# The last sum layer adds x to each chunk and stores it, with no stage of its own for the last residual and for the range flags

## The chip, the cores and the metric

One Trainium2 chip, of which the kernel uses 1 core. The metric is the device time of one execution in microseconds (us), lower is better. Three runs of the kernel before took 1791.92 to 1794.75 us, with a median of 1793.38 us.

## The reference

A network of four graph layers over N = 3125 nodes of D = 128 features and E = 53125 directed edges (25000 random pairs in both directions and a loop on each node, sorted by destination). Each of the four adds its result to a running x; each works on h = relu(layernorm(x)):

```python
h = jnp.maximum(_layernorm(x, axis=-1), 0.0)
x = x + _L0_gnn_ref(h, edge_attr_128, edge_index, ...)   # attention over edges
h = jnp.maximum(_layernorm(x, axis=-1), 0.0)
x = x + _L1_gnn_ref(h, edge_index, ...)                  # three attention layers
h = jnp.maximum(_layernorm(x, axis=-1), 0.0)
x = x + _L2_gnn_ref(h, edge_index, ...)                  # one local attention
h = jnp.maximum(_layernorm(x, axis=-1), 0.0)
x = x + _L3_gnn_ref(h, edge_index, ...)                  # three sum layers
return x
```

The change concerns the last of them, the three sum layers, and the last addition:

```python
for l in range(3):
    agg = jax.ops.segment_sum(h[src], dst, num_segments=n)
    z = h + agg
    z = z @ W1[l] + b1[l]
    z = (z - bn_mean[l]) * jax.lax.rsqrt(bn_var[l] + BN_EPS) * gamma[l] + beta[l]
    z = jax.nn.relu(z)
    h = jax.nn.relu(z @ W2[l] + b2[l])
```

## The kernel before, in words

**Stages.** The program is a row of stages. In a stage each engine has its own instruction list; at its end all engines meet, semaphores are cleared and they meet once more (`end_stage`, L71 to L75, and the block's own meeting). No instruction of a stage starts before the last of the one ahead is done, and a stage that stores waits for its stores to land before it ends. The order is: edge attention (`edges`), the graph attention layers (`gat_layers`), residual r1, local attention, residual r2, the sum layers (`gin`), residual r3, `too_wide`, and then the branch at L2400.

**Nodes.** The nodes lie in NB = 25 blocks of P = 128; node 128 b + p is on partition p in block b. A chunk is GB = 5 blocks (CHUNK = 640 nodes), so there are NG = 5 chunks. Block 24, the last, holds only REST = 53 real nodes. The features of all nodes, h, are the tile hN, 128 partitions x 3200 fp32 (1600 KB). The running x lies in DRAM between the stages (x_dram, x_dram2, x_dram3).

**`gin`, the sum layers (L2182 to L2362).** h is kept as a sum of three bf16 parts. The inputs of layer 0 and layer 2 lie in `i_first`, those of layer 1 in the memory of hN itself (`in_hN`, chunks 0 to 2) and in `i_extra` (chunks 3 and 4). A layer goes through its five output chunks in ORDER = 4, 0, 1, 2, 3; n = 5 l + i counts them over all three layers, 0 to 14. For each, TensorE runs 150 matmuls (25 blocks x 3 parts x 2 halves of the 640 columns) of the parts of h against the adjacency counts (L2268, `aggregate`), 128 x 320 or, in chunk 4, 128 x 245 in the second half. Then VectorE copies the sums out of PSUM (L2349, or L2351 and L2352 in chunk 4), TensorE multiplies by W1 (L2242, `first_product`), ScalarE scales and applies relu (L2298), TensorE multiplies by W2 (L2250, `second_product`), and VectorE adds b2 (L2354) into the tile `rest`, which is the same memory as `z`. In layers 0 and 1 ScalarE and VectorE split relu(rest) into three parts for the next layer (L2305 to L2309, L2360, L2362). In layer 2 ScalarE writes relu(rest) into hN as fp32 (L2302). PSUM has two sets of banks for the aggregates, and the two products of chunk n - 1 are issued from inside the aggregate of chunk n (after its blocks 2 and 6), so that TensorE has matmuls while the other engines work on chunk n - 1. Only the last chunk, n = 14, has its products after the last aggregate. SyncE only issues nine small loads at the stage's start and then waits for the end of the stage.

**Residual r3 (`residual` with no target, L1158 to L1196).** SyncE loads x_dram3 into the tile r_x, 1600 KB, in one transfer. VectorE waits for it and adds hN in one instruction (L1193). Then SyncE stores the 24 full blocks to the output, 1536 KB, and ScalarE's queue stores the 53 rows of the last block, 26.5 KB (L1181). SyncE waits for both (semaphore x_out at 32).

**`too_wide` (L2377 to L2383).** Two tiny VectorE instructions make an integer flag out of four numbers (`ranges`) that the attention stages left: whether some logits spread too widely for the fast way. The branch at L2400 reads the flag; if it were set, all layers would be computed again in a safer way. With these inputs it is not set.

Of the kernel before, what the change touches and what calls it, by code (L numbers as in the profile page):

```python
# [26 lines left out]
N = 3125  # L27
E = 53125
D = 128
P = 128  # L30
# [28 lines left out]
def build(nc, T, out):  # L59

    ctx = ExitStack()
    with ctx:
# [1089 lines left out]
        def residual(tag, hN, source, target=None, loops=None):  # L1152


            last = target is None
            with ExitStack() as s:
# [8 lines left out]
                with nc.Block() as block:  # L1165
                    @block.sync
                    def _(sp):
                        sp.dma_start(xN[:, :, :], node_view(source)).then_inc(x_in, 16)
                        sp.wait_ge(x_new, 1)
                        if last:  # L1170
                            sp.dma_start(out[0:FULL * P, :].rearrange("(b p) d -> p b d", p=P), xN[:, 0:FULL, :]).then_inc(x_out, 16)
                            sp.wait_ge(x_out, 32)
                        else:
                            sp.dma_start(node_view(target), xN[:, :, :]).then_inc(x_out, 16)
                            sp.wait_ge(x_out, 16)

                    @block.scalar
                    def _(act):
                        if last:
                            act.wait_ge(x_new, 1)  # L1180
                            nc.scalar.dma_start(out[FULL * P:N, :], xN[0:REST, FULL, :]).then_inc(x_out, 16)  # L1181
                        else:
                            square_and_root(act, hN, vN, st, norm)

                    @block.vector
                    def _(dve):
                        if loops is not None:
                            v = flat[:, 0:(NB - 1) * own_block].rearrange("p (b n) -> p b n", n=own_block)[:, :, 0:P]
                            nc.vector.tensor_tensor(v, v, identb[:, :].unsqueeze(1).broadcast_to([P, NB - 1, P]), loops)
                            v = flat[:, (NB - 1) * own_block:NB * NP]  # L1190
                            nc.vector.tensor_tensor(v, v, identb[:, :], loops)
# [3 lines left out]
                        if not last:  # L1195
                            layernorm_relu(step, dve, xN, hN, vN, st, norm, None)  # L1196
# [985 lines left out]
        def gin(hN):  # L2182
# [12 lines left out]
            with ExitStack() as s:  # L2195
# [15 lines left out]
                names = ("in", "cols_t", "cols_c", "sd", "sd_d", "rows", "h_split", "sum", "part", "left", "h_next", "h_out", "agg", "z_ready", "m1", "m1_act", "bn")  # L2211
# [243 lines left out]
```

## Time and profile before

| | |
|---|---|
| median of 3 runs | 1793.38 us (1791.92 to 1794.75) |
| the profiled execution's own time | 1792.61 us |
| its span (first to last instruction) | 1790.8 us |
| around the span | 1.8 us |
| TensorE matmul busy | 1525.0 us, 85% of the span |
| VectorE busy | 1084.3 us, 61% |
| ScalarE busy | 468.7 us, 26% |
| GpSimd busy | 451.9 us, 25% |
| mean granted TensorE clock | 0.924 of full speed |

Times in the profile are us from the start of the span. PE is TensorE, PEld its weight loads, DVE VectorE, ACT ScalarE, POOL GpSimd and SP SyncE; a q behind the name (SPq, PEq) is that engine's sequencer, which issues transfers and waits. L1193 is line 1193 of the kernel. A name such as `r_x<-x_dram` is what an instruction writes and what it reads. Idle time in square brackets is the time for which the engine stood still before an instruction, and what released it.

### The profile page before, as it was taken

The numbers are of one execution on the slowest core, as the hardware profiler recorded it, in microseconds if no ns is written. First come the engines' busy times: TensorE is split into PE (matmuls) and PEld (weight loads), VectorE is DVE, ScalarE is ACT, GpSimd is POOL, SyncE is SP. The second block draws the span as 40 slices with busy tenths as digits, with TensorE's granted clock in tenths as the row PEclk, the third lists the DMA queues.
The fourth block names the chain that finished last, engine by engine and source line by source line (L and its number), as shares of the span: only waits on it lengthen the run. The fifth ranks groups of instructions, "written<-read, shape, count | busy, mean of one in ns | idle before, by whom it ended". The sixth has DMA issues, their size and how long they took to land. (4 is left out here: it accounts for less than half of the span.)

```text
span 1790.8 us, 31649 instructions
## 1 busy us (share of the span) xinstructions
PE 1525.0 (85%) x11033; PEld 1215.7 (68%) x11033; DVE 1084.3 (61%) x2747; ACT 468.7 (26%) x1104; POOL 451.9 (25%) x470
## 2 busy tenths in 40 slices
PE   3699999999999647999799889942999199999993
PEld 3466666666666446999699889941666177777772
DVE  8588888888888656787677678866222731111101
ACT  3144444434443215000201020004666101111100
POOL 5577777777777410000000000000000000000000
PEclk9699999999999757999899989975999599999997
DMA  7644444444444130000000000020000300000002
GB/s 266 153 117 122 122 122 122 123 122 118 119 115 120 42 90 26 1 1 1 4 1 1 1 3 1 1 74 3 0 0 0 87 1 0 1 1 0 1 0 73
DMA packets 86926, 96.58 MB, mean 54 GB/s; under 512 B 15397, under 2 KB 77334, under 8 KB 86406
## 3 DMA queue, kind: packets, MB, share of 16 engines
q1 hardware_dynamic: 72474, 66.67, 12.4%
q0 software_dynamic: 13344, 27.57, 6.6%
q8 instruction: 75, 1.23, 0.3%
q10 hardware_dynamic: 972, 0.62, 0.1%
q14 instruction: 61, 0.50, 0.1%
HBM read 75.97 MB, written 11.46 MB: 49 GB/s over the span
## 5 line engine op out<-in xcount | busy, mean ns | idle before, releaser
L388 POOL DMA_INDIRECT e_q<-q_table,src_i x417 | 420.5, 1008 | 160.4 <-issue 145.7
L1646 DVE SCALAR_TENSOR_TENSOR g_acc<-g_acc,g_al,counts 128x640 f32<-128x640 f32 x375 | 324.9, 882 | 97.8 <-PE g_ps L1718 86.6
L1718 PE MATMUL g_ps<-g_val,g_acc 128*128 128x129 f32 x2500 | 285.8, 277 | 4.0 <-ACT g_val L1596 1.9
L1718 PEld LDWEIGHTS g_ps<-g_val,g_acc 128*128 128x128 f32 x2500 | 283.9, 194 | 4.7 <-ACT g_val L1596 4.3
L2268 PE MATMUL i_pZ<-counts,i_first 128*128 (+1 forms) x1500 | 205.0, 298 | 0.4 <-DVE i_cols L2326 0.3
L833 PE MATMUL e_pC<-e_koh,e_loh 128*128 128x448 bf16 x834 | 177.8, 337 | 22.9 <-DVE e_koh L628 20.5
L2268 PEld LDWEIGHTS i_pZ<-counts,i_first 128*128 128x128 bf16 x1500 | 147.7, 99 | 55.4 <-issue 1.5
L628 DVE TENSOR_SCALAR e_koh<-e_iota,e_key 128x800 bf16<-128x800 f16 x417 | 171.3, 437 | 0.2 <-PE e_pC L833 0.2
L651 DVE CUSTOM_DVE_ANT_0 e_z<-e_z,e_a,e_lin 128x128 f32<-128x128 f32 x417 | 125.1, 347 | 67.5 <-ACT e_z L489 67.5
L833 PEld LDWEIGHTS e_pC<-e_koh,e_loh 128*128 128x128 bf16 x834 | 75.4, 98 | 121.1 <-DVE e_koh L628 44.1
L478 ACT ACTIVATE e_found<-e_pC 128x448 bf16<-128x448 f32 (+1 forms) x278 | 124.7, 502 | 101.9 <-PE e_pC L833 101.9
L1718 PE MATMUL g_ps<-hN,g_acc 128*128 128x129 f32 x1250 | 143.6, 277 | 2.1 <-DVE g_acc L1646 1.9
L1718 PEld LDWEIGHTS g_ps<-hN,g_acc 128*128 128x128 f32 x1250 | 142.3, 194 | 2.5 <-ACT hN L1596 2.1
L810 PE MATMUL e_pZ<-e_q,ident 128*128 128x387 f32 x278 | 129.0, 546 | 14.9 <-DMA e_q<-q_table,src_i 14.2
L2056 PE MATMUL l_pO<-l_space,l_turn 128*128 128x387 bf16 x625 | 126.4, 333 | 12.1 <-ACT l_turn L1988 11.6
L847 PE MATMUL e_pZ<-e_kwin,e_doh 32*128 32x129 f32 x834 | 130.8, 289 | 0.0
L844 PEld LDWEIGHTS e_pZ<-e_w,e_eT 128*128 128x128 f32 x834 | 111.0, 194 | 20.8 <-issue 8.3
L844 PE MATMUL e_pZ<-e_w,e_eT 128*128 128x129 f32 x834 | 117.4, 277 | 7.2 <-DMA e_kwin<-k_table 7.2
L847 PEld LDWEIGHTS e_pZ<-e_kwin,e_doh 32*128 32x128 f32 x834 | 104.0, 187 | 17.1 <-issue 0.5
L2349 DVE COPY i_z<-i_pZ 128x640 f32<-128x640 f32 x12 | 9.9, 824 | 140.1 <-PE i_pZ L2268 140.1
L1941 POOL MEMSET l_turn<- 128x128 f32 x1 | 0.2, 204 | 357.4 <-POOLq L74 357.4
L2056 PEld LDWEIGHTS l_pO<-l_space,l_turn 128*128 128x128 bf16 x625 | 56.3, 99 | 41.0 <-ACT l_turn L1988 11.8
(330 smaller groups left out, 1616.9 us busy)
## 6 DMA issues: line engine op xcount, KB each, us to landing
e_eT<-in_edge_T SPq DMA_DIRECT2D x139, 192.0 KB
counts<-counts SPq DMA_DIRECT2D x3, 2400.0 KB, 16.4
e_drow<-in_dst_jp SPq DMA_DIRECT2D x139, 48.0 KB
e_q<-q_table,src_i POOLq DMA_INDIRECT x417
x_dram<-r_x SPq DMA_DIRECT2D x2, 1600.0 KB
e_kwin<-k_table SPq DMA_DIRECT2D x139, 16.1 KB
k_table<-counts SPq DMA_DIRECT2D x5, 322.5 KB, 8.0
hN<-v_table SPq DMA_DIRECT2D x5, 320.0 KB, 5.8
```

The costliest lines, as they stand in the source:

```text
L388: nc.gpsimd.indirect_dma_start(out=q_rows[:, g % RING, k, :], out_offset=None, in_=table, in_offset=bass.IndirectOffsetOnAxis(ap=ids[:, g, ...
L478: ins = nc.scalar.activation(found[:, g % 2, b0 * WIN:b1 * WIN], pC[:, o:o + (b1 - b0) * WIN], ACT.Copy)
L628: nc.vector.tensor_scalar(key_oh[:, n % KS, :], iota[:, :], key[:, g, k:k + 1], None, ALU.is_equal).then_inc(S["key_ready"], 1)
L651: ins = nc.vector.tensor_tensor_reduce(out=v, in0=v, in1=a_row[:, :], scale=1.0, scalar=linear[:, g % 2, k:k + 1], op0=ALU.mult, op1=ALU.a ...
L810: nc.tensor.matmul(pZ[g % 2][:, 0:XW], ident[:, :], q_rows[:, g % RING, :, :].rearrange("p t d -> p (t d)"), start=False, stop=True, skip_ ...
L833: ins = nc.tensor.matmul(pC[:, o:o + (b1 - b0) * WIN], lo_oh[:, g % 2, k, :], key_oh[:, n % KS, b0 * WIN:b1 * WIN], start=(k == 0), stop=( ...
L844: nc.tensor.matmul(pZ[g % 2][:, k * XD:(k + 1) * XD], eT[:, g % EDGE_RING, k * P:(k + 1) * P], weT, start=(k == 0), stop=False, skip_group ...
L847: ins = nc.tensor.matmul(pZ[g % 2][:, k * XD:(k + 1) * XD], dst_oh[quad(g % QUAD), g // QUAD % 2, k, :], k_win[quad(g % QUAD), g // QUAD % ...
L1646: nc.vector.scalar_tensor_tensor(ring[:, n % SLOT, :], r[:, c % 2, :], C[:, b:b + 1], counts[:, b, c * CHUNK:(c + 1) * CHUNK], ALU.max, AL ...
L1718: ins = nc.tensor.matmul(pO[c % 2][:, at(k, WD):at(k, WD) + WD], ring[:, n % SLOT, k * P:(k + 1) * P], val[:, b, :], start=(b == 0 and k i ...
L2056: ins = nc.tensor.matmul(pO[:, par * 512:par * 512 + 3 * WD], turn[:, g % 3, k * P:(k + 1) * P], parts[:, g * GB + k, :, :].rearrange("p t ...
L2268: ins = nc.tensor.matmul(pZ[par][:, h * 512:h * 512 + w_h], group(l, b // GB)[:, b % GB, t, :], counts[:, b, at:at + w_h] if short else co ...
```

## The change

`gin` is given the DRAM table of x. Once layer 1's last aggregate is done (semaphore `agg` at 10), nothing reads hN's memory any more, and SyncE loads x there (1600 KB, named `x` now). In layer 2 ScalarE's relu into hN is gone; instead VectorE computes x = max(rest, 0) + x for the chunk with one SCALAR_TENSOR_TENSOR right behind its addition of b2. SyncE stores each chunk as it becomes ready: 256 KB for the four full blocks of chunk 4, then 320 KB each for chunks 0 to 3. ScalarE's queue stores the 53 rows after the first of them. SyncE waits for all six at the end. The two flag instructions move into VectorE's list in `gin`, ahead of layer 0's chunks. The stages r3 and `too_wide` are gone, with their ends. (The way that is taken when the flag is set is changed alike.) What is left of `residual` for r1 and r2 is the same as before.

```diff
@@ -1149,10 +1149,9 @@
 
             return sync, gpsimd, vector, scalar, tensor
 
-        def residual(tag, hN, source, target=None, loops=None):
-
-
-            last = target is None
+        def residual(tag, hN, source, target, loops):
+
+
             with ExitStack() as s:
                 xN = sb(s, f"{tag}_x", [P, NB, D], fp32)
                 vN = sb(s, f"{tag}_v", [P, NB, D], fp32)
@@ -1167,33 +1166,23 @@
                     def _(sp):
                         sp.dma_start(xN[:, :, :], node_view(source)).then_inc(x_in, 16)
                         sp.wait_ge(x_new, 1)
-                        if last:
-                            sp.dma_start(out[0:FULL * P, :].rearrange("(b p) d -> p b d", p=P), xN[:, 0:FULL, :]).then_inc(x_out, 16)
-                            sp.wait_ge(x_out, 32)
-                        else:
-                            sp.dma_start(node_view(target), xN[:, :, :]).then_inc(x_out, 16)
-                            sp.wait_ge(x_out, 16)
+                        sp.dma_start(node_view(target), xN[:, :, :]).then_inc(x_out, 16)
+                        sp.wait_ge(x_out, 16)
 
                     @block.scalar
                     def _(act):
-                        if last:
-                            act.wait_ge(x_new, 1)
-                            nc.scalar.dma_start(out[FULL * P:N, :], xN[0:REST, FULL, :]).then_inc(x_out, 16)
-                        else:
-                            square_and_root(act, hN, vN, st, norm)
+                        square_and_root(act, hN, vN, st, norm)
 
                     @block.vector
                     def _(dve):
-                        if loops is not None:
-                            v = flat[:, 0:(NB - 1) * own_block].rearrange("p (b n) -> p b n", n=own_block)[:, :, 0:P]
-                            nc.vector.tensor_tensor(v, v, identb[:, :].unsqueeze(1).broadcast_to([P, NB - 1, P]), loops)
-                            v = flat[:, (NB - 1) * own_block:NB * NP]
-                            nc.vector.tensor_tensor(v, v, identb[:, :], loops)
+                        v = flat[:, 0:(NB - 1) * own_block].rearrange("p (b n) -> p b n", n=own_block)[:, :, 0:P]
+                        nc.vector.tensor_tensor(v, v, identb[:, :].unsqueeze(1).broadcast_to([P, NB - 1, P]), loops)
+                        v = flat[:, (NB - 1) * own_block:NB * NP]
+                        nc.vector.tensor_tensor(v, v, identb[:, :], loops)
                         dve.wait_ge(x_in, 16)
                         nc.vector.tensor_tensor(xN[:, :, :], xN[:, :, :], hN[:, :, :], ALU.add).then_inc(x_new, 1)
                         dve.wait_ge(x_new, 1)
-                        if not last:
-                            layernorm_relu(step, dve, xN, hN, vN, st, norm, None)
+                        layernorm_relu(step, dve, xN, hN, vN, st, norm, None)
 
 
         def norm_again(tag, hN, source):
@@ -2179,7 +2168,7 @@
                             ins.then_inc(S["p_used"], 1)
 
 
-        def gin(hN):
+        def gin(hN, source):
 
 
 
@@ -2208,7 +2197,10 @@
                 pZ = [pb(s, f"i_pZ{k}", [P, 1024]) for k in range(2)]
                 pM = pb(s, "i_pM", [P, 1024])
                 pT = pb(s, "i_pT", [P, 1024])
-                names = ("in", "cols_t", "cols_c", "sd", "sd_d", "rows", "h_split", "sum", "part", "left", "h_next", "h_out", "agg", "z_ready", "m1", "m1_act", "bn")
+
+                x = hN[:, :, :]
+                x_in = sem("i_x_in")
+                names = ("x_new", "x_out", "in", "cols_t", "cols_c", "sd", "sd_d", "rows", "h_split", "sum", "part", "left", "h_next", "agg", "z_ready", "m1", "m1_act", "bn")
                 S = {n: sem(f"i_{n}") for n in names}
                 step = Chain("i_dve", nc.vector)
 
@@ -2230,6 +2222,14 @@
                         sp.dma_start(w[:, :, 0, :], T["L3_gnn_W1"].rearrange("l i o -> i l o")).then_inc(S["in"], 16)
                         sp.dma_start(w[:, :, 1, :], T["L3_gnn_W2"].rearrange("l i o -> i l o")).then_inc(S["in"], 16)
                         sp.dma_start(b2_rows, T["L3_gnn_b2"].unsqueeze(0).broadcast_to([P, L, D])).then_inc(S["in"], 16)
+                        sp.wait_ge(S["agg"], (L - 1) * NG)
+                        sp.wait_ge(S["h_split"], NG)
+                        sp.dma_start(x, node_view(source)).then_inc(x_in, 16)
+                        for i, c in enumerate(ORDER):
+                            n = min(GB, FULL - c * GB)
+                            sp.wait_ge(S["x_new"], i + 1)
+                            sp.dma_start(out[c * CHUNK:c * CHUNK + n * P, :].rearrange("(b p) d -> p b d", p=P), x[:, c * GB:c * GB + n, :]).then_inc(S["x_out"], 16)
+                        sp.wait_ge(S["x_out"], 16 * (NG + 1))
 
                     @block.tensor
                     def _(pe):
@@ -2299,7 +2299,9 @@
                                                      scale=cols[:, GAMMA][:, l:l + 1]).then_inc(S["m1_act"], 1)
                                 act.wait_ge(S["sum"], n + 2)
                                 if l == L - 1:
-                                    nc.scalar.activation(hN[:, c * GB:(c + 1) * GB, :], rest, ACT.Relu).then_inc(S["h_out"], 1)
+                                    if c == NG - 1:
+                                        act.wait_ge(S["x_new"], 1)
+                                        nc.scalar.dma_start(out[FULL * P:N, :], x[0:REST, FULL, :]).then_inc(S["x_out"], 16)
                                     continue
                                 o = group(l + 1, c)
                                 nc.scalar.activation(o[:, :, 0, :], rest, ACT.Relu).then_inc(S["part"], 1)
@@ -2337,14 +2339,16 @@
                         step(nc.vector.tensor_tensor(cols[:, B1], cols[:, B1], cols[:, GAMMA], ALU.mult))
                         nc.vector.tensor_tensor(cols[:, BETA], cols[:, BETA], cols[:, B1], ALU.add).then_inc(S["bn"], 1)
                         dve.wait_ge(S["h_split"], NG)
+                        step(nc.vector.tensor_reduce(ranges[:, 4:5], ranges[:, 0:4], AX.X, ALU.max))
+                        step(nc.vector.tensor_copy(flag[:, :], ranges[:, 4:5]))
                         for l in range(L):
                             for i, c in enumerate(ORDER):
                                 n = l * NG + i
                                 dve.wait_ge(S["agg"], n + 1)
+                                if n:
+                                    dve.wait_ge(S["h_next"], min(n, (L - 1) * NG))
                                 if l == L - 1 and i:
-                                    dve.wait_ge(S["h_out"], i)
-                                elif n:
-                                    dve.wait_ge(S["h_next"], n)
+                                    dve.wait_ge(S["x_new"], i)
                                 if i:
                                     nc.vector.tensor_copy(z[:, :].rearrange("p (h n) -> p h n", h=2), halves(pZ[n % 2])).then_inc(S["z_ready"], 1)
                                 else:
@@ -2354,6 +2358,11 @@
                                 nc.vector.tensor_tensor(rest, pT[:, 0:CHUNK].rearrange("p (b d) -> p b d", b=GB),
                                                         b2_rows[:, l, :].unsqueeze(1).broadcast_to([P, GB, D]), ALU.add).then_inc(S["sum"], 1)
                                 if l == L - 1:
+                                    dve.wait_ge(S["sum"], n + 2)
+                                    if i == 0:
+                                        dve.wait_ge(x_in, 16)
+                                    v = x[:, c * GB:(c + 1) * GB, :]
+                                    nc.vector.scalar_tensor_tensor(v, rest, 0.0, v, ALU.max, ALU.add).then_inc(S["x_new"], 1)
                                     continue
                                 o = group(l + 1, c)
                                 dve.wait_ge(S["part"], 2 * n + 1)
@@ -2373,15 +2382,6 @@
         hbuf = sb(ctx, "hN", [P, NB * (D + 1)], fp32)
         hN = hbuf[:, 0:NP].rearrange("p (b d) -> p b d", b=NB)
 
-
-        def too_wide():
-            step = Chain("w_dve", nc.vector)
-            with nc.Block() as block:
-                @block.vector
-                def _(dve):
-                    step(nc.vector.tensor_reduce(ranges[:, 4:5], ranges[:, 0:4], AX.X, ALU.max))
-                    step(nc.vector.tensor_copy(flag[:, :], ranges[:, 4:5]))
-
         gat_layers(hbuf, False, src_i, dst_i, tiles, flag)
         end_stage()
         residual("r1", hN, x_dram, x_dram2, loops=ALU.subtract)
@@ -2390,11 +2390,7 @@
         end_stage()
         residual("r2", hN, x_dram2, x_dram3, loops=ALU.add)
         end_stage()
-        gin(hN)
-        end_stage()
-        residual("r3", hN, x_dram3)
-        end_stage()
-        too_wide()
+        gin(hN, x_dram3)
         end_stage()
 
         with nc.If(nc.values_load(flag[0:1, 0:1], min_val=0, max_val=1) > 0):
@@ -2410,9 +2406,7 @@
             end_stage()
             residual("q2", hN, x_dram2, x_dram3, loops=ALU.add)
             end_stage()
-            gin(hN)
-            end_stage()
-            residual("q3", hN, x_dram3)
+            gin(hN, x_dram3)
             end_stage()
```

## Rows read from the trace of the kernel before

**Rows 1.** The page's first line.

```profile
span 1790.8 us, 31649 instructions
```

**Rows 2.** Timeline of the span's end: start us, us, engine, line, operation.

```profile
1762.70 0.82 DVE L2354 TENSOR_TENSOR i_z<-i_pT,scores 128x640 f32<-128x640 f32 x1 [3.79 <-PE i_pT L2250]
1763.56 0.74 ACT L2302 ACTIVATE hN<-i_z 128x640 f32<-128x640 f32 x1 [2.33 <-DVE i_z L2354]
1765.13 0.71 SPq L1168 DMA_DIRECT2D r_x<-x_dram  x1
1772.97 3.49 DVE L1193 TENSOR_TENSOR r_x<-r_x,hN 128x3200 f32<-128x3200 f32 x1 [9.44 <-DMA r_x<-x_dram]
1776.49 0.38 SPq L1171 DMA_DIRECT2D out_x<-r_x  x1
1776.49 0.25 ACTq L1181 DMA_DIRECT2D out_x<-r_x  x1
1785.22 0.16 DVE L2382 TENSOR_REDUCE ranges<-ranges 128x1 f32<-128x4 f32 x1 [8.76 <-PEq L74]
1785.41 0.15 DVE L2383 CAST many<-ranges 128x1 int32<-128x1 f32 x1
```

**Rows 3.** Waits of SyncE's queue, 1560 to 1791: total us, times, longest.

```profile
SPq L1165 <- DMA out_x<-r_x: 7.5, 1, 7.5
```

**Rows 4.** Windows: length, busy us (instructions) by engine, granted clock, DMA share, GB/s.

```profile
1781.00:1782.00 1.00, 0.00 (x0) 0.00 (x0) 0.00 (x0) 0.00 (x0) 0.00 (x0) 0.50 1.02 290
...
1783.00:1784.00 1.00, 0.00 (x0) 0.00 (x0) 0.00 (x0) 0.00 (x0) 0.00 (x0) 0.50 0.07 22
```

**Rows 5.** Timeline around the first chunk of the last sum layer.

```profile
1647.56 0.83 DVE L2349 COPY i_z<-i_pZ 128x640 f32<-128x640 f32 x1 [10.59 <-PE i_pZ L2268]
...
1675.72 0.82 DVE L2354 TENSOR_TENSOR i_z<-i_pT,scores 128x640 f32<-128x640 f32 x1 [7.08 <-PE i_pT L2250]
1676.58 0.74 ACT L2302 ACTIVATE hN<-i_z 128x640 f32<-128x640 f32 x1 [4.35 <-DVE i_z L2354]
1690.39 0.82 DVE L2349 COPY i_z<-i_pZ 128x640 f32<-128x640 f32 x1 [13.84 <-PE i_pZ L2268]
...
1693.91 0.88 ACT L2298 ACTIVATE i_t<-i_pM,i_cols 128x640 f32<-128x640 f32 x1 [16.60 <-PE i_pM L2242]
```

**Rows 6.** Groups by line and shape, 1531 to 1791: busy us, mean ns | idle us.

```profile
L2360 DVE SCALAR_TENSOR_TENSOR i_z<-i_z,i_first 128x640 f32<-128x640 f32 x5 | 4.1, 825 | 4.0 <-ACT i_first L2305 4.0
```

**Rows 7.** The tile x_dram: the five 320 KB stores of an earlier stage (L1367).

```profile
L1367 SPq DMA_DIRECT2D x_dram<-g_acc x5: 359/360/881, 665.1 to 680.1; - x5
...
DMA to landing us min/median/max: 2.3/2.4/4.5
```

**Rows 8.** SyncE's waits from 640 to 720: the last of those five stores.

```profile
SPq L1356 <- DMA x_dram<-g_acc: 2.0, 1, 2.0
```

**Rows 9.** Timeline of VectorE at the start of the sum layers.

```profile
1444.03 0.16 DVE L2338 TENSOR_TENSOR i_cols<-i_cols 128x3 f32<-128x3 f32 x1
1446.84 0.49 DVE L2351 COPY i_z<-i_pZ 128x320 f32<-128x320 f32 x1 [2.64 <-PE i_pZ L2268]
```

**Rows 10.** Windows: edge stage, start of the sum layers, a program fetch.

```profile
200.00:240.00 40.00, 38.98 (x230) 26.91 (x229) 36.03 (x133) 16.04 (x46) 30.73 (x31) 1.00 0.46 124
...
1428.00:1430.00 2.00, 2.00 (x10) 1.30 (x9) 1.93 (x3) 0.00 (x0) 0.00 (x0) 0.50 0.00 0
1430.00:1434.00 4.00, 4.00 (x33) 3.10 (x31) 3.83 (x6) 0.00 (x0) 0.00 (x0) 0.91 0.00 0
...
1656.00:1657.00 1.00, 1.00 (x10) 0.82 (x9) 0.56 (x1) 0.41 (x1) 0.00 (x0) 1.00 0.06 16
```

**Rows 11.** TensorE by shape, 1425 to 1430 and 1434 to 1440.

```profile
L2268 PE MATMUL i_pZ<-counts,i_first 128*128 128x320 bf16 x9 | 4.2, 470 | 0.3 <-DVE i_cols L2326 0.3
...
L2268 PE MATMUL i_pZ<-counts,i_first 128*128 128x320 bf16 x26 | 6.3, 299 | 0.0
```

**Rows 12.** Window of a program fetch behind the last stage.

```profile
1787.80:1788.20 0.40, 0.00 (x0) 0.00 (x0) 0.00 (x0) 0.00 (x0) 0.00 (x0) 0.50 0.19 61
```

**Rows 13.** The page's chain of work that ended last, in order of time.

```profile
1785.22 0.17 DVE ranges L2382
```

## The prediction

> **What bounds the kernel now.** The stages run one behind the other, so the change is worth what its own stretch of the span is worth. I read the page's head first: the span is 1790.8 us [rows 1], and the execution took 1792.61 us, so 1.8 us lie around it. The chain of waits on the page is of no help here: it ends in the first of the two flag instructions at 1785.22 [rows 13] and finds no releaser ahead of it, since a stage's end is no semaphore that it can follow. So I read the timeline of the last 28 us [rows 2], and followed what each entry waits for.
>
> From VectorE's last addition of b2 (starts 1762.70, ends 1763.52) everything is one thread of work with nothing beside it [rows 2]:
> - ScalarE's relu into hN, done at 1764.30: 0.78 us
> - end of stage, until SyncE issues the load of x at 1765.13: 0.83
> - the load of x, until VectorE starts at 1772.97: 7.84
> - the addition of 3200 elements a partition, until both stores are issued at 1776.49: 3.52
> - the stores. SyncE's issue took 0.38 us and it then waited 7.5 us [rows 3], so they had landed at 1784.37: 7.88
> - end of stage, until the flag instruction at 1785.22: 0.85
> - the two flag instructions, done at 1785.56: 0.34
> - the program's tail (end of stage, reading the flag, branch), until 1790.80: 5.24
>
> The eight terms make 27.28 us. Ahead of them TensorE sets the pace of the sum layers: it is busy all the time around chunk n = 10, while VectorE waits 13.84 us for the aggregate of the next chunk and ScalarE 16.60 us for its product [rows 5].
>
> **What the change takes out.** The relu as a step of its own (0.78), one end of stage (0.83), the load (7.84), the large addition (3.52), the large stores (7.88), the second end of stage (0.85) and the flag's place at the end (0.34): 22.04 us. The tail stays, as there is still an end of stage, a flag to read and a branch over the same code.
>
> **What it puts on the path.** Only what belongs to the last chunk, n = 14, lies behind the addition of b2 at 1763.52.
>
> First, the SCALAR_TENSOR_TENSOR over 128x640. The same operation in the same loop takes 825 ns with one bf16 input [rows 6]. Here both inputs are fp32. The cheapest neighbour is the large addition, 3.49 us for 3200 elements [rows 2] or 0.70 us for 640; I take 0.82, since ADD, COPY and SCALAR_TENSOR_TENSOR all stand at 0.82 for 640 elements in this loop. With 0.03 us for the wait on the instruction ahead of it and 0.03 until SyncE issues (3.49 us from 1772.97 end at 1776.46, the store is issued at 1776.49 [rows 2]), that is 0.88 us.
>
> Second, the last store, 320 KB. The nearest rows are five stores of 320 KB from SyncE into DRAM in an earlier stage: 2.3 to 4.5 us from issue to landing, median 2.4 [rows 7]. For the last of those SyncE's own wait was 2.0 us behind an issue of 0.36 [rows 7, 8], so 2.36 us in all; that is exactly this case, a last store with nothing behind it. The old output store would say more: 7.88 us for 1536 KB. It ran at 290 GB/s, all engines busy, but in its last microsecond only 22 GB/s moved, at a DMA share of 0.07, which is one engine of sixteen [rows 4]. That is ScalarE's 26.5 KB store of 53 rows, which took 1.2 us at this rate and kept SyncE waiting. After the change that store is issued at about 1677.4, long before the end. So I take 2.36 us; the bounds are 2.3 and 4.5.
>
> The Trainium skill has two rules on this. "DMA: Bandwidth & Descriptors", section on why a DMA increments its semaphore by 16, says that a transfer is spread over the largest number of engines up to 16 that divides its slowest dimension; 53 is a prime, so one engine, and by that rule too the small store is what ended last: the trace agrees, with its share of 0.07. The same page gives in its section on the two cost components about 2.0 us for setup and completion, beside the bytes. An estimate from it would be 2.0 + 1.1 = 3.1 us for the last store instead of 2.36, and a time 0.8 us longer than mine; the row at 2.36 us speaks against it.
>
> The path is now 0.88 + 2.36 + 5.24 = 8.48 us instead of 27.28. The saving is **18.8 us**.
>
> **What is moved beside other work.**
> - The load of x. SyncE's wait (`agg` at 10) ends with the aggregate that VectorE copies at 1647.56 [rows 5]. Its other semaphore was full long before, and SyncE has nothing else to do. With the 7.84 us of the old load, x is there at 1655.4. The first use is behind VectorE's addition at 1675.72 + 0.82 = 1676.54 [rows 5]: 21.1 us of slack. Without that cover it would cost up to 7.8 us, and VectorE's copy of the next chunk would be late next.
> - The five new VectorE instructions, 0.85 us each. The first runs from about 1676.57 to 1677.4 and the next thing VectorE does is at 1690.39 [rows 5]: 13.0 us of slack. Chunks 11 to 13 repeat this; the fifth was counted above. Uncovered, four would cost 3.4 us.
> - ScalarE waits on the first of them with its small store, until 1677.4, plus 0.25 us of issue [rows 2]. Behind it in its queue is the scaling of chunk 11 at 1693.91 [rows 5]: 16 us of slack. Its five relus (0.74 us each) fall away.
> - The first four stores, 256 and 320 KB. SyncE waits for each chunk in turn, 19 to 23 us apart, and a store needs 2.4 to 4.5 us [rows 7]. Nothing is queued behind them but the next store.
> - The flag. Two small instructions, 0.37 us, stand between 1444.19 and VectorE's next work at 1446.84, which waits 2.64 us for TensorE [rows 9]. Cost nothing; uncovered it would be 0.37 us.
> - What TensorE loses from 1600 KB going into SBUF beside it. The trace has no large transfer beside these matmuls, so I bound it. Below: nothing, as in the edge stage, where TensorE was busy 38.98 of 40 us at full clock with 124 GB/s moving [rows 10]. Above: it stands still for the whole load, 7.8 us, for instance because a fetch of program code queues behind the load. I take zero: a fetch is seen at 1656, 16 GB/s over one microsecond with TensorE busy throughout [rows 10], and by then the load has landed.
>
> **How the sum is placed.** 1792.61 - 18.8 = 1773.8 us for the profiled execution. The median of the runs is 0.77 us above that execution, so I forecast 1793.38 - 18.8 = **1774.6 us**. A difference under 0.2% (3.6 us) is about what a measurement of this kernel can't tell from no change.
>
> **Rivals.**
> - *The end is dearer than counted.* The store into the output is slow to land by itself, not because of the 53 rows. Then it costs what the old one did besides its bytes: 1536 KB at 290 GB/s would be 5.4 us, so 2.5 us fixed, plus 1.1 for 320 KB: 3.6 us, and 1775.8 us in all. With the slowest of the five neighbours, 4.5 us [rows 7], 1776.7. For it: these are the only stores into that tensor. Against: the share of 0.07 in the last microsecond [rows 4]. By the page's fixed cost of the Trainium skill it would be 1775.4, as worked out above.
> - *The load holds TensorE up.* It stands for 7.8 us at 1648, and then starts at half clock. At the stage's start, after a long pause, the clock was 0.50 until 1430 and 0.91 on average over the next 4 us [rows 10], so about 4.9 us at half pace. At half clock 18 matmuls took 4.18 us (0.232 each), at full clock 52 took 6.0 (0.115) [rows 11] (one of the two shapes stands there for each); 4.9 us at half pace lose 2.5 us. The time would be 1774.6 + 7.8 + 2.5 = 1784.9. Against it: the edge stage, and the slack of the fetches [rows 10].
> - *Slower: the transfers cost TensorE its clock.* If the load and the stores beside layer 2 leave gaps in TensorE's work such that the granted clock stays at 0.5 through the layer, its 750 matmuls take 0.117 us more each: 88 us, against 18.8 saved, 1862 us. It decides at 22.4 / 0.117 = 191 matmuls at half clock, one and a quarter of the five chunks. For it: the clock is seen at 0.5 whenever TensorE has paused long. Against: only idle stretches show that, and the edge stage holds full clock with far more traffic than 1.5 MB over 100 us [rows 10].
> - *The saving is larger.* The tail's 5.24 us hold the last fetches of program code (61 GB/s over 0.4 us at 1787.8 [rows 12]). With less code ahead of the branch they may come at another moment. I can't see by how much; 1 to 3 us either way, so 1771.6 at the low end.
>
> **Chances.** The sum as made, within 1773 to 1776.9 (this holds the dearer store): 0.78, of which the dearer store 0.13. A shorter tail, 1770.5 to 1773: 0.08. Load or longer tail in the way, 1777 to 1786: 0.10. The clock, slower: 0.03. Elsewhere (a stretch ahead of the change moves, though its instructions are the same): 0.01. The range 1770.5 to 1780 holds the first two and half of the third, a little over 0.9; I keep it that wide because the tail and the traffic beside TensorE are not in the trace. Faster 0.96, same 0.01, slower 0.03.
>
> **What would show it.** In the profile after: the addition of b2 of chunk 14 still at 1762.7; a SCALAR_TENSOR_TENSOR x<-z of 0.82 us five times; x's load issued near 1647.6, no VectorE wait for it; TensorE without a gap and at clock 1.00 from 1648 to 1758; a last store issued at 1764.4 with a SyncE wait of 2.0 us; and a span of about 1772.0. It would be wrong if the addition of chunk 14 came later than 1763 (then TensorE was disturbed), if SyncE's last wait were over 4 us, or if more than 6 us lay behind it.

## The result

The changed kernel takes 1775.62 us (median of 4 runs, 1775.01 to 1777.71) against 1794.07 us (4 runs, 1791.92 to 1795.41) for the kernel before: 18.45 us less, a ratio of 0.99 with a 95% interval of 0.9887 to 0.9912. The forecast was 1774.6 us, or 18.8 us less.

The profiled execution took 1777.71 us, the slowest of the four. Its page begins:

```profile
span 1776.1 us, 31606 instructions
```

Its span is only 14.7 us shorter than the 1790.8 us before [rows 1]. So the first thing to explain is the 4 us that this one execution did not save. The timeline of the last chunk, n = 14, from the copy of its aggregate to the last store:

```profile
1761.35 0.82 DVE L2353 COPY i_z<-i_pZ 128x640 f32<-128x640 f32 x1 [12.99 <-PE i_pZ L2268]
...
1763.66 0.88 ACT L2298 ACTIVATE i_t<-i_pM,i_cols 128x640 f32<-128x640 f32 x1 [20.42 <-PE i_pM L2242]
...
1764.59 2.28 PE L2250 MATMUL i_pT<-i_w,i_t 128*128 128x128 f32 x10 [1.02 <-ACT i_t L2298]
1766.91 0.82 DVE L2358 TENSOR_TENSOR i_z<-i_pT,scores 128x640 f32<-128x640 f32 x1 [4.74 <-PE i_pT L2250]
1767.77 0.82 DVE L2365 SCALAR_TENSOR_TENSOR hN<-i_z,hN 128x640 f32<-128x640 f32 x1
1768.62 0.37 SPq L2231 DMA_DIRECT2D out_x<-hN  x1
```

SyncE's waits in the changed kernel's trace, from 1560 on (total us, times, longest):

```profile
SPq L2227 <- PE i_pZ L2268: 204.6, 1, 204.6
SPq L2231 <- DVE hN L2365: 115.5, 5, 29.1
SPq L2217 <- DMA out_x<-hN: 2.0, 1, 2.0
```

The copies that this is measured against are the one of chunk 14 in the trace before and the one of chunk 9 in the changed kernel's:

```profile
1758.09 0.82 DVE L2349 COPY i_z<-i_pZ 128x640 f32<-128x640 f32 x1 [13.85 <-PE i_pZ L2268]
```

```profile
1650.82 0.83 DVE L2353 COPY i_z<-i_pZ 128x640 f32<-128x640 f32 x1 [10.59 <-PE i_pZ L2268]
```

Two things are to be seen. First, the copy at 1761.35 is 3.26 us later than the one at 1758.09 in the trace before, and it is late already when the last sum layer begins: the copy of chunk 9 stands at 1650.82 here, at 1647.56 before [rows 5]. Both distances are 110.53 us, so layer 2 itself takes what it took. Second, the ten matmuls of the last product take 2.28 us; before they took 1.38 us. In the timeline before, VectorE's addition of b2 starts 4.61 us after the copy (1762.70 [rows 2] less 1758.09), here 5.56. The windows of the changed kernel's trace name the cause (granted clock behind the five busy times):

```profile
1764.40:1764.80 0.40, 0.21 (x1) 0.21 (x2) 0.00 (x0) 0.14 (x1) 0.00 (x0) 1.00 0.00 0
1764.80:1765.20 0.40, 0.40 (x4) 0.40 (x4) 0.00 (x0) 0.00 (x0) 0.00 (x0) 0.60 0.00 0
1765.20:1765.60 0.40, 0.40 (x4) 0.40 (x3) 0.00 (x0) 0.00 (x0) 0.00 (x0) 0.50 0.00 0
```

TensorE's clock fell from 2.4 to 1.2 GHz about 0.3 us into that product, after an aggregate that kept it fully busy and two pauses of about 1 us each. Behind the last SCALAR_TENSOR_TENSOR all goes as forecast, to within 0.2 us.

### The profile page after: what moved, and what is told of

It is laid out like the page before. It is cut to its first block and busy times, and to the rows that moved or that the text cites. A ratio compares the mean times of both kernels' runs of the same rounds, so it can differ in the third digit from the quotient of the medians.

```text
span 1776.1 us, 31606 instructions
## 1 busy us (share of the span) xinstructions
PE 1527.8 (86%) x11033; PEld 1217.6 (69%) x11033; DVE 1086.7 (61%) x2751; ACT 465.3 (26%) x1099; POOL 452.0 (25%) x470
```

## The experiments

Since the arrival at the sum layers scatters, as the runs below show, a part's price is read as a distance within one trace: from the start of the copy of the last aggregate (chunk 14) to the end of the span. Before: 1790.8 - 1758.09 = 32.71 us. The changed kernel's first profile: 1776.1 - 1761.35 = 14.75. The column "product" is the distance from that copy to the addition of b2. A span and a wait are given to 0.1 us, so a distance to the end is no more exact than that.

| kernel | copy of chunk 14 | span | copy to end | product | SyncE's last wait |
|---|---|---|---|---|---|
| before | 1758.09 | 1790.8 | 32.71 | 4.61 | 7.5 |
| changed | 1761.35 | 1776.1 | 14.75 | 5.56 | 2.0 |
| e1, changed again | 1760.80 | 1774.6 | 13.80 | 4.67 | 2.0 |
| e2, one store | 1756.48 | 1774.7 | 18.22 | 5.50 | 5.6 |
| e10, the same again | 1759.38 | 1776.9 | 17.52 | 4.67 | 5.6 |
| e3, flags' own stage | 1765.75 | 1780.5 | 14.75 | 4.66 | 2.0 |
| e4, x late | 1768.16 | 1781.8 | 13.64 | 4.67 | 2.0 |
| e5, traffic | 1765.88 | 1779.7 | 13.82 | 4.67 | 2.0 |
| e6, last chunk split | 1761.66 | 1773.7 | 12.04 | - | 1.6 |
| e7, 53 rows last | 1762.02 | 1776.7 | 14.68 | 4.66 | 3.0 |
| e8, before without 53 rows | 1761.04 | 1793.3 | 32.26 | 4.62 | 6.5 |

**e1: the changed kernel again.** No edit.

> The changed kernel, unaltered, once more. The forecast's sum says 18.8 us less than the kernel before. Theory A (the 3.3 us by which the profiled execution reached the sum layers late, and the 1.0 us that its last products took longer, belong to that execution and not to the change): the median is again 18.2 to 19.0 us under the kernel before, layer 2 takes as long as before (113.8 us from the copy of chunk 9 at L2353 to the end of the addition of b2 of chunk 14... 110.53 us between the copies of chunk 9 and of chunk 14), and the late arrival has another size this time. Theory B (the change itself moves the stages ahead of it): the arrival at the sum layers is again about 3.3 us later than 1418.8, and the time is 15 us under the kernel before.

(The 113.8 us in it is a slip of the pen; the distance that was compared is the 110.53 us that stands behind it.) Measured: 1776.40 us (5 runs, 1772.23 to 1782.13) against 1796.69 for the kernel before on that chip, ratio 0.9888 (0.9868 to 0.9907). That is 20.3 us less, more than the 18.2 to 19.0 that theory A named and far more than the 15 of theory B; the interval runs from 16.7 to 23.7 us. The first load of the sum layers was issued at 1421.48; 1418.84 in the trace before, 1422.08 in the changed kernel's first. In this one trace the arrival is 2.6 us later than before, close to the 3.3 us of theory B, so e1 alone does not decide. All twelve profiles together do: three are of the kernel before or versions of it (1418.84; 1421.84 in e8, 1420.16 in e9), nine of the changed path, and it lies between 1417.2 (e2) and 1426.5 (e3 and e5), although all the instructions ahead of it are the same. Most of it is there already when the edge stage is over: its successor's first store of x (line 1367 before, 1356 after) is issued at 665.1 in the trace before, at 668.5 in the changed kernel's, at 663.5 in e2 and 672.0 in e5. So theory A holds for the late arrival: it is scatter that any version shows, most of it from the edge stage. A shift by the change of 1 or 2 us inside that scatter is not excluded. From chunk 9 to 14 it is 110.53 us again, and the product takes 4.67 us at full clock. The distance to the end is 13.80 us, 18.91 less than before, where 18.8 was forecast. The timeline:

```profile
1765.47 0.82 DVE L2358 TENSOR_TENSOR i_z<-i_pT,scores 128x640 f32<-128x640 f32 x1 [3.84 <-PE i_pT L2250]
1766.33 0.82 DVE L2365 SCALAR_TENSOR_TENSOR hN<-i_z,hN 128x640 f32<-128x640 f32 x1
1767.18 0.37 SPq L2231 DMA_DIRECT2D out_x<-hN  x1
```

**e2 and e10: one store at the end.**

```diff
-                        for i, c in enumerate(ORDER):
-                            n = min(GB, FULL - c * GB)
-                            sp.wait_ge(S["x_new"], i + 1)
-                            sp.dma_start(out[c * CHUNK:c * CHUNK + n * P, :]..., x[:, c * GB:c * GB + n, :]).then_inc(S["x_out"], 16)
-                        sp.wait_ge(S["x_out"], 16 * (NG + 1))
+                        sp.wait_ge(S["x_new"], NG)
+                        sp.dma_start(out[0:FULL * P, :]..., x[:, 0:FULL, :]).then_inc(S["x_out"], 16)
+                        sp.wait_ge(S["x_out"], 32)
```

> The changed kernel with one part undone: the 24 full blocks are stored in one transfer of 1536 KB when the last chunk is ready, instead of in five. The 53 rows still go early. By the forecast the last store then costs what the old one did without the 53 rows, 7.88 - 1.2 = 6.7 us instead of 2.36, so 4.3 us more than the changed kernel, with a last wait of SyncE of 6.3 us. The rival (the output tensor lands slowly, whatever the 53 rows do) says a last wait of 7.5 us as before and 5.1 us more.

Measured: 1781.98 us (4 runs, 1776.40 to 1783.06), 5.6 over e1 on the same chip, where single runs of e1 lie up to 10 us apart; in the traces, with the product at full clock (e10), 17.52 us to the end, 3.7 over e1. SyncE's last wait is 5.6 us, less than either theory said. The direction is the forecast's, the size is not: the 6.3 us were worked out at 290 GB/s, but this store ran faster. Its windows (DMA share and GB/s last):

```profile
1764.60:1765.60 1.00, 0.00 (x0) 0.00 (x0) 0.00 (x0) 0.00 (x0) 0.00 (x0) 0.50 0.99 298
1765.60:1766.60 1.00, 0.00 (x0) 0.00 (x0) 0.00 (x0) 0.00 (x0) 0.00 (x0) 0.50 1.15 350
1766.60:1767.60 1.00, 0.00 (x0) 0.00 (x0) 0.00 (x0) 0.00 (x0) 0.00 (x0) 0.50 1.14 347
```

So of the 5.5 us by which the last wait shrank in the change, 1.0 comes from the 53 rows (e8), 0.9 from the faster rate out of hN's memory, and 3.6 from storing in parts.

**e3: the flags' own stage.** The two flag instructions are taken out of `gin` and stand as `too_wide()` with its `end_stage()` behind it again.

```diff
-                        step(nc.vector.tensor_reduce(ranges[:, 4:5], ranges[:, 0:4], AX.X, ALU.max))
-                        step(nc.vector.tensor_copy(flag[:, :], ranges[:, 4:5]))
...
         gin(hN, x_dram3)
         end_stage()
+        too_wide()
+        end_stage()
```

> The changed kernel with one part undone: the two flag instructions are a stage of their own again, behind the sum layers. By the forecast 0.85 + 0.34 = 1.2 us more, all of it behind the last store. The rival (program fetches behind the last stage change with the code ahead of the branch) says 1 to 3 us more or less than that.

Measured: 1780.21 us (4 runs, 1775.54 to 1782.44), which says nothing about one microsecond. In the trace 14.75 us to the end, 0.95 over e1:

```profile
1772.12 0.37 SPq L2231 DMA_DIRECT2D out_x<-hN  x1
1775.44 0.16 DVE L2389 TENSOR_REDUCE ranges<-ranges 128x1 f32<-128x4 f32 x1 [3.34 <-PEq L74]
1775.63 0.15 DVE L2390 CAST many<-ranges 128x1 int32<-128x1 f32 x1
```

The store has landed at 1774.49 (issue, plus 0.37, plus 2.0), the flag instruction starts 0.95 us later and both are done at 1775.78: 1.29 us as a stage. The tail behind it is 4.7 us, though, and 5.05 in e1. Behind the same flag stage it is 5.2 us in the three traces of the kernel before (before, e8, e9). Why the tail is 0.3 us longer in e1 and 0.5 us longer there is not shown.

**e4: x loaded late.**

```diff
-                        sp.wait_ge(S["agg"], (L - 1) * NG)
+                        sp.wait_ge(S["agg"], (L - 1) * NG + 2)
```

> The changed kernel with the load of x issued two aggregates later (agg at 12 instead of 10), which takes its cover away. The load would be issued near 1690.4 and land 7.8 us later, so VectorE's copy of chunk 11 comes 8.7 us late; TensorE has 1.3 us of slack until its product. Forecast: TensorE stands for 7.4 us. Theory A, only the stall: 7.4 us over the changed kernel. Theory B, the clock falls after the stall and gives back 2.5 us less: 9.9 us over the changed kernel. If the load were limited by something else than the 7.8 us seen, another number.

Measured: 1786.22 us (4 runs, 1783.46 to 1787.56), 9.8 over e1 on the same chip. In the trace the distance from the copy of chunk 9 (1648.74) to that of chunk 14 (1768.16) is 119.42 us, 8.89 over the 110.53. The timeline and the windows of the stall:

```profile
1691.63 0.71 SPq L2227 DMA_DIRECT2D hN<-x_dram  x1
1698.95 0.83 DVE L2365 SCALAR_TENSOR_TENSOR hN<-i_z,hN 128x640 f32<-128x640 f32 x1 [21.22 <-DMA hN<-x_dram]
...
1699.91 0.82 DVE L2353 COPY i_z<-i_pZ 128x640 f32<-128x640 f32 x1
...
1700.79 2.50 PE L2242 MATMUL i_pM<-i_z,i_w 128*128 128x320 f32 x4 [6.81 <-DVE i_z L2353]
```

```profile
1694.00:1696.00 2.00, 0.00 (x0) 0.00 (x0) 0.00 (x0) 0.00 (x0) 0.00 (x0) 1.00 1.03 354
1696.00:1698.00 2.00, 0.00 (x0) 0.00 (x0) 0.00 (x0) 0.00 (x0) 0.00 (x0) 0.92 1.02 374
1698.00:1700.00 2.00, 0.00 (x0) 0.00 (x0) 0.91 (x2) 0.00 (x0) 0.00 (x0) 0.50 0.08 28
...
1704.00:1706.00 2.00, 2.00 (x15) 1.35 (x14) 0.00 (x0) 0.22 (x1) 0.00 (x0) 0.88 0.00 0
```

TensorE stood for 6.8 us (7.4 expected; the load took 7.3 us instead of 7.8), and 2.1 us of the 8.89 are left (2.5 expected). Of these about 1.8 are its work at 1.2 GHz from 1700.79 to about 1704.5, since 3.7 us at half pace do 1.85 us of work; the last 0.2 us or so are not placed. Theory B holds: a wait that reaches TensorE costs about a third more than its length here.

**e5: traffic beside the last layer.**

```diff
+                busy = [sem(f"i_busy{k}") for k in range(2)]
...
+                    @block.gpsimd
+                    def _(pool):
+                        spare = x_dram2.rearrange("(p b) d -> p (b d)", p=P)
+                        pool.wait_ge(S["agg"], (L - 1) * NG)
+                        for k in range(18):
+                            if k > 1:
+                                pool.wait_ge(busy[k % 2], 16 * (k // 2))
+                            nc.gpsimd.dma_start(spare[:, (k % 2) * (NP // 2):(k % 2 + 1) * (NP // 2)], counts[:, k, :].bitcast(fp32)).then_inc(busy[k % 2], 16)
+                        for k in range(2):
+                            pool.wait_ge(busy[k], 16 * 9)
```

> The changed kernel with added traffic beside the last sum layer: GpSimd, idle there, issues 18 stores of 800 KB each (6400 B a partition, read from the adjacency counts, written to a DRAM table that is not used any more), two in flight, from the moment when x's load is issued. 14.7 MB at about 290 GB/s are some 51 us of traffic. Theory A (transfers do not touch TensorE here): chunks 10 to 14 keep their 22.6 us pace and the granted clock stays at 1.00; the load of x takes up to twice or three times as long and still lands within its 21 us of slack; time unchanged within 0.5 us. Theory B (they hold TensorE up or cost it its clock): chunks 10 to 12 get longer than 22.6 us, the time grows by more than 3 us. If x lands after its slack, VectorE waits in L2365 and the growth is that wait.

Measured: 1780.83 us (4 runs, 1777.80 to 1781.37), on a chip where the kernel before took 1797.51 (13 runs), ratio 0.9907 (0.9890 to 0.9923). That median looks like 4 us of loss beside e1's ratio, but the trace places it: this profiled execution came to the sum layers at 1426.54, 7.7 us later than before, of which 6.9 stand there already behind the edge stage. From the copy of chunk 9 (1655.35) to that of chunk 14 (1765.88) it is 110.53 us, to the hundredth as without traffic. The windows, 10 us each:

```profile
1665.00:1675.00 10.00, 10.00 (x85) 8.15 (x84) 0.89 (x2) 1.47 (x2) 2.13 (x4) 1.00 0.86 349
1675.00:1685.00 10.00, 10.00 (x74) 7.51 (x73) 2.26 (x4) 0.88 (x1) 2.13 (x4) 1.00 0.93 374
1685.00:1695.00 10.00, 10.00 (x76) 7.19 (x75) 0.20 (x1) 0.00 (x0) 2.13 (x4) 1.00 0.90 351
```

TensorE is busy throughout and its clock stays at 1.00 with 349 to 374 GB/s moving. x's load took 11.2 us from issue to landing instead of 7.0 in the changed kernel, still inside its 21 us of slack. Two of the rivals fall with this: the load does not hold TensorE up, and transfers beside this layer do not cost it its clock.

**e6: the last chunk in two parts.** In the last chunk alone (n = 14), TensorE's part of the edit:

```diff
-                        first_product(L - 1, n)
-                        second_product(L - 1, n)
+                        for h in range(2):
+                            pe.wait_ge(S["z_ready"], n + 3 + h)
+                            nc.tensor.matmul(pM[:, h * 512:h * 512 + HW], w[:, L - 1, 0, :], z[:, h * HW:(h + 1) * HW], ...).then_inc(S["m1"], 1)
+                        pe.wait_ge(S["sum"], n + 1)
+                        for h, ks in enumerate(((0, 1), (2, 3, 4))):
+                            pe.wait_ge(S["m1_act"], n + 1 + h)
+                            for k in ks:
+                                at = k * P + h * 2 * P
+                                ins = nc.tensor.matmul(pT[:, at:at + P], t1[:, k * P:(k + 1) * P], w[:, L - 1, 1, :], ...)
+                            ins.then_inc(S["rows"], 1)
```

ScalarE scales, and VectorE copies, adds b2 and adds x in the same two parts; SyncE stores blocks 0 and 1 and then blocks 2 to 4.

> A version meant to be faster: in the last chunk alone the work behind the last aggregate is cut in two, so that engines overlap. VectorE copies the two halves of 320 columns apart, TensorE and ScalarE follow half by half, the second product gives blocks 0 and 1 and then blocks 2 to 4 (into another PSUM bank), and VectorE adds and stores them apart (128 and 192 KB). Estimate from the rows: 6.3 us between the copy's start and the end of the last SCALAR_TENSOR_TENSOR become about 4.7, and the last store is 0.4 us shorter: 2.0 us less than the changed kernel, 20.8 less than the kernel before. The rival says the extra fixed cost of each instruction eats it: under 0.5 us.

Measured: 1775.77 us (4 runs, 1775.08 to 1777.28), ratio to the kernel before 0.9886 (0.9870 to 0.9903). In the trace 12.04 us to the end, 1.76 less than e1 (2.0 expected): from the copy's start to the end of the last SCALAR_TENSOR_TENSOR 4.90 us instead of 6.35, and a last wait of 1.6 us instead of 2.0. The 1.76 us belong to the path, but the ratio alone (e1: 0.9888) can't tell this version from the change.

**e7: the 53 rows last.**

```diff
-                                    if c == NG - 1:
-                                        act.wait_ge(S["x_new"], 1)
+                                    if c == ORDER[-1]:
+                                        act.wait_ge(S["x_new"], NG)
```

> The changed kernel with ScalarE's store of the 53 rows issued after the last chunk instead of after the first. By the forecast's reading (this store runs on one engine at 22 GB/s, 1.2 us of transfer alone and later when it shares) the last landing comes 0.5 to 1.2 us later: SyncE's last wait is 2.5 to 3.2 us instead of 2.0. The rival (the 53 rows never mattered) says 2.0 us again.

Measured: 1779.34 us (4 runs, 1776.14 to 1781.57). In the trace SyncE's last wait is 3.0 us, and it is 14.68 us to the end, 0.88 over e1. Its windows show the same tail as [rows 4]: 295 GB/s, and then one engine's trickle.

```profile
1770.00:1770.40 0.40, 0.00 (x0) 0.00 (x0) 0.00 (x0) 0.00 (x0) 0.00 (x0) 0.50 0.99 295
1770.40:1770.80 0.40, 0.00 (x0) 0.00 (x0) 0.00 (x0) 0.00 (x0) 0.00 (x0) 0.50 0.08 23
1770.80:1771.20 0.40, 0.00 (x0) 0.00 (x0) 0.00 (x0) 0.00 (x0) 0.00 (x0) 0.50 0.07 22
```

**e8: the kernel before without the store of the 53 rows.** ScalarE's store is left out and SyncE waits for 16 instead of 32, so the last 53 rows of the output are not written.

```diff
-                            nc.scalar.dma_start(out[FULL * P:N, :], xN[0:REST, FULL, :]).then_inc(x_out, 16)
...
-                            sp.wait_ge(x_out, 32)
+                            sp.wait_ge(x_out, 16)
```

> The kernel before without ScalarE's store of the 53 rows, which leaves the last 53 rows of the output unwritten. By the forecast's reading SyncE's last wait falls from 7.5 us to 6.3 to 6.5, as one microsecond at 22 GB/s ended it. The rival (the output tensor lands slowly) says 7.5 us again.

Measured: SyncE's last wait 6.5 us instead of 7.5 [rows 3], as forecast to within the 0.1 us that the profile shows. The distance to the end fell by 0.45 only, since r3's load and addition took 11.94 us here (from 1768.09 to 1780.03) and 11.36 before. The time is 1796.40 us (10 runs) against 1797.51 (13 runs), ratio 0.9997 (0.9987 to 1.0006), an interval from 2.3 us less to 1.1 us more: the runs don't resolve this difference.

**e9: the tile r_x moved by 32 bytes.** The store ran at 350 GB/s from hN's memory and at 290 from r_x, so a cause was looked for in the place of the tile.

```diff
+                pad = sb(s, f"{tag}_pad", [P, 8], fp32)
                 xN = sb(s, f"{tag}_x", [P, NB, D], fp32)
```

> The kernel before with 32 more bytes a partition in front of the tile r_x, in the stages r1, r2 and r3. The store of 1536 KB moved at 290 GB/s from r_x but at 350 from the memory of hN (e2_one_store), and x's load at 291 into r_x but at up to 397 into hN. Theory A (the place of the tile in a partition sets the rate): the loads and stores of r_x now run at about 350, and SyncE's last wait is near 6.6 instead of 7.5 us. Theory B (something else in the stage does): 290 GB/s and 7.5 us again.

> The kernel with one store of 1536 KB from hN's memory once more, beside the padded one. If its rate belongs to the place of the tile, SyncE's last wait is 5.6 us again; if it was chance, it lies anywhere between 5.6 and 6.3.

Measured, with one run each on a chip where the kernel before took 1797.88 us: 1794.35 us in e9, 1778.53 in e10. In the traces SyncE's last wait is 7.5 us again in e9, whose store moved at 288 to 295 GB/s, and 5.6 us again in e10. The rate belongs to the kernel and not to chance, but 32 bytes don't change it. Theory A as stated (any place) is not excluded by one step; this shift is. The cause stays open.

## Why the prediction was right

**The place of the gain.** The eight terms of 27.28 us were taken from one thread of work, and each that was to fall away did. Behind the addition of b2 the forecast had 8.48 us; e1 shows 1774.6 - 1766.29 = 8.31, the changed kernel's first profile 1776.1 - 1767.73 = 8.37.

**Term by term, in e1.** From the addition's end to the issue of the last store 0.89 us (0.88 forecast; the instruction takes 0.82 with two fp32 inputs, as with one bf16 input [rows 6]). The store 0.37 + 2.0 = 2.37 us (2.36). The tail 5.05 (5.24). The largest miss is the tail, 0.2 us in the change's favour. With it, the removal of the flags' stage saved 0.85 + 0.34 + 0.19 = 1.38 us against the kernel before, where the sum had 1.19; put back in e3, the stage cost only 0.95. The two measurements miss the sum in opposite directions, so what this stage is worth is known only as 0.95 to 1.4 us. The rival of another tail, 1 to 3 us either way, is not borne out: in the eight traces of the changed path other than e3 the tail is 4.9 to 5.15 us.

**The last store.** The median of the nearest rows [rows 7] and the single wait of 2.0 us [rows 8] gave the right value. The old output store was dear for the reason given: e8 takes the 53 rows away and the wait falls by 1.0 us, e7 puts them back at the end and it grows by 1.0. For the rule of the Trainium skill that the sum was weighed against (page "DMA: Bandwidth & Descriptors", section on the two cost components), about 2.0 us of fixed cost and so an estimate of 3.1 us for this store, the trace disagrees: 2.37 us in all. The page gives that figure for transfers issued by GpSimd, though, which the forecast left out; this store is SyncE's, so the trace only shows that the figure does not carry over to it. The rival of the dearer end, at 1775.8 us, would have been within half a microsecond of the measured median, but for another reason; its term measured 2.37 and not 3.6.

**What was moved beside other work cost nothing.** The flag instructions stand at 1447.37 to 1447.71 in the changed kernel, with 2.39 us of VectorE's idle time behind them; VectorE came to them some 3.3 us later than in the trace before, and TensorE's first sums as well. The first addition of x ran from 1679.84 to 1680.66, before a wait of 12.98 us. x's load landed in 7.0 us. The distance of 110.53 us over layer 2 is the same in every trace but e4's, where it was meant to change.

**The rivals of the load and of the clock** had 0.10 and 0.03. e5 shows them wrong with six times the traffic that the change adds (17.72 MB over layer 2 where the change has 2.98). e4 shows that the mechanism was priced well where it does apply: 8.9 us measured, 9.9 worked out. The price of the clock rival was read too low, at 88 us: its 0.115 us for a matmul comes from the narrow chunk 4. In e1 a full chunk of layer 2 takes 22.56 us, of which 2.72 are the two products, so 0.132 us for each of its 150 matmuls, and half clock over the layer would cost about 97 us, an estimate from these numbers.

**What the sum did not hold.** It took chunk 14's products as they were before. In the changed kernel's first profile and in e2 the clock fell during the last product and cost 0.89 and 0.83 us (5.56 and 5.50 against 4.67); in six other profiles of the changed path it did not. In all eight the last aggregate and its products are unedited, and the pauses between them are the same to 0.01 us, so nothing in the edits tells the two from the six. Whether the change makes such a fall likelier is open: it did not occur in the three traces of the kernel before, whose second pause is 0.98 us where it is 1.02 here. The profiled span adds up: 18.91 saved in e1, less 3.26 of late arrival, 0.89 of clock and 0.06 of the rest, is 14.7.

**The sign of being wrong.** The forecast said that it would be wrong if the addition of chunk 14 came later than 1763, as TensorE would then have been disturbed. It came at 1766.91, and at 1765.47 in e1, and yet layer 2 took its 110.53 us. The sign was badly set: it is a time from the start of the span, and the same addition stands at 1765.66 in e8 and 1764.05 in e9, which have no load beside the layer at all. The chance of 0.01 for a stretch ahead of the change that moves was far too low, since the arrival scatters by 9.3 us.

**The placing.** 18.8 us were taken off the median of the three runs shown, not off the profiled execution. That was worth more than expected: had the forecast been checked on the one profiled execution alone, it would have seemed 4 us wrong. That the medians met it so closely is in part luck: four runs each gave 18.45 us, with an interval from 15.8 to 20.3, and e1 gave 20.3. What is shown to a few tenths is the sum of the path, 18.91 us in e1 for 18.8.

## What to carry to other kernels

A stage that only loads, adds and stores is worth its whole length when its work can be laid chunk by chunk beside a stage that another engine bounds; here 22 us of it left the path and 3.3 came back, the last chunk's addition and store. Price the part that stays by the last chunk alone, and look at what ends the old store: here 26.5 KB on one engine took the last microsecond of a transfer of 1.5 MB. When a saving of 1% is to be read from one trace, measure it as a distance from a common event near the change, as the arrival there can scatter by more than the parts in question. A sign of being wrong should be such a distance too.

## What the runs showed that was not expected

- The same instructions ahead of the change ended anywhere within 9.3 us (1417.2 to 1426.5 over twelve profiles), most of it in the edge stage.
- The granted clock fell from 2.4 to 1.2 GHz in the last product, behind a fully busy aggregate and two pauses of about 1 us, in two of eight profiles of that path; the same pauses passed at full clock in the other six.
- 1536 KB left hN's memory at 350 GB/s (e2, and the same wait in e10) and r_x at 290 (before and e8), and x's load reached 397 GB/s into hN's memory. Into r_x, in stage r1 of the trace before, it was 289 to 324, though e8 had one microsecond at 362 there:

```profile
1654.00:1655.00 1.00, 1.00 (x10) 0.82 (x9) 0.00 (x0) 0.41 (x1) 0.00 (x0) 1.00 1.06 397
1655.00:1656.00 1.00, 1.00 (x11) 0.81 (x10) 0.00 (x0) 0.00 (x0) 0.00 (x0) 1.00 1.04 383
```

  (e1, beside TensorE at work). A shift of r_x by 32 bytes did not change the wait for the store (7.5 us); the cause is open.
